# One recurrent layer pair on one core: POOL's setup placed in the written order, the experts' second bias moved to the mix, y copied by ACT, matmuls issued at the start

## The chip, the cores and the metric

The kernel runs on one NeuronCore of one Trainium2 chip. The metric is device time in microseconds (us) from launch to end, the median of some runs. The profile is of one execution; its span is counted from the first recorded instruction to the last. The engines are named as the profile names them: PE (matrix engine), PEld (its weight loads), DVE (vector), ACT (scalar, functions by table), POOL (GpSimd) and SP (issues most DMAs).

## The reference, cut to what matters

Input x has 4 batches of 512 tokens with 128 features. Two layers follow, each `x = x + s * silu(ffn)`, both branches fed by the same layer norm.

```
xn = layernorm(x)
s  = gated attention: silu(xn W_uv + b) -> u, v, base; relu(q k^T / S)^2 v, times u, W_out      (layer 0)
g  = routed experts (8 experts, 4 groups, top 2, hidden 64) + a shared gated unit               (layer 0)
x  = x + s * silu(g)
xn = layernorm(x)
s  = selective scan: sigmoid(conv(xn W1)) -> u; delta = softplus; 16 states per channel,
     h = exp(delta A) h + delta B u;  y = sum_n h_n C_n + u D;  (y * sigmoid(xn W2 + b2)) Wo + bo  (layer 1)
g  = sum over the top 2 of 8 experts of p_e * (relu(xn w1_e + b1_e) w2_e + b2_e),  hidden 512   (layer 1)
x  = x + s * silu(g)
```

p_e is the softmax over all 8 experts, not renormalized over the two that are kept. Therefore the two weighted biases of a token are one product: a row of 8 weights, zero but for the two kept ones, times the 8 x 128 matrix b2.

## The kernel before, in words

One batch of 512 tokens is 4 tiles of 128. The work is cut into some 800 named stages, and the text SCHEDULE (L87) lists them in one order, written out by hand or by a planner. Each engine's program walks the same list and emits what it owns of each stage, so the list sets the order of work on every engine, and of the DMAs that SP issues (cload, xproj, open, slot_y, done). The engines run freely against each other through semaphores. The batches are taken in the order 2, 3, 1, 0; a stage name such as `step.3.15` holds the batch's place in that order and the number of the state.

**Start.** SP issues x, the weights `wa`, three more x, `wb`, `w1c` and two fills of the slot buffers. POOL makes the identity (L481, L483), a zero tile, 12 memsets (L491), 3 iotas (L494) and 6 masks (L498 to L508), and then prepares the convolution taps: it waits for three DMAs and makes `tap_b` (L516), `w1c` (L519) and `skip` (L524). Only then does it enter the list, whose first stage is `stats.0.0`: DVE takes mean and variance (L1044, L1047), POOL makes 1/sqrt (L532, L534), DVE normalizes (`norm`, L1053), PE transposes (`xt`, L783), ACT copies out (L611). Everything else of a batch follows from that.

**Layer 1's scan.** For each batch and each of 16 states: `bcast` (PE, B over the partitions, L926), `decay` (ACT, two Exp, L735), `drive` (DVE, L1255), `step` (DVE, the scan itself over 2 x 512 columns, L1273), `cload` (SP, C over the partitions), `cmul` (POOL, times C, L542), `sum` (PE adds into `p_y` by the identity, L945; for the first three batches POOL adds each pair first, L549). `ring` has 8 buffers, `decay` 3, `cs` 4. `scan_out` (DVE, L1281) and `wo1` end a batch.

**Layer 1's experts.** They run in two groups of two batches. DVE ranks the experts (`rank`, `pick`) and finds each token's place (`route1_slots`). POOL scatters the rows into 23 slots of 128 rows per group by indirect DMAs (`scatter`, L559; four per stage). `open` (SP) starts the loads of weights and rows. For each of the 46 slots: `slot_t` (PE transposes, L974; ACT copies, L743), `slot_h` (4 matmuls, L980; ACT four Relu with the first bias, L750), `slot_y` (4 matmuls into one, L987; DVE adds the second bias on the way out of PSUM, L1329; SP stores the slot). The weights of a slot come as one block of 1156 columns, 128 of which are b2 written out over the 128 partitions. POOL gathers each token's two rows of a batch by 8 indirect DMAs (`gather`, L570), `mix` weights and adds them (DVE, L1335 and L1338; ACT Silu, L757) and `done` multiplies, adds and stores. `gather` of group 1 waits until all of the group's slots are stored.

All matmul stages share 3 PSUM banks in turn: a stage waits until the engine that reads its bank's last tenant (the table CONSUMER) has emptied it.

## Time and profile before

| what | before |
|---|---|
| median of 3 runs | 455.77 us (454.87 to 458.35) |
| profiled execution: its own time | 451.65 us |
| profiled execution: its span | 448.9 us |
| PE, DVE, POOL, ACT busy | 373.3, 364.6, 289.6, 270.4 us |

The profiled execution has 2.75 us around its span, and its time is 4.1 us under the median of the runs. An engine's busy time is the time in which its instructions run; waiting and issuing are not counted. A row that ends in `[.. <- X]` tells how long the engine sat idle ahead of it and what ended that.

### The profile page before, as it was taken

How to read it: one execution, taken by the hardware profiler on the slowest of the kernel's cores; microseconds unless marked ns; L12 is line 12 of the kernel's file. 1: busy time of each engine (PE TensorE's matmuls, PEld its weight loads, DVE VectorE, ACT ScalarE, POOL GpSimd, SP SyncE). 2: the span in 40 equal slices, each digit the busy share in tenths (PEclk: the TensorE clock that was granted, in tenths of full speed). 3: DMA queues.
4: the chain of work that ended last, by engine and by line, in shares of the span. 5: the costliest groups of instructions: out<-in, count | busy, mean ns of one | idle time of the engine just before them, and what ended most of it. 6: DMA issues, size and time to landing. Idle time of an engine off the chain costs nothing.

```text
span 448.9 us, 6006 instructions
## 1 busy us (share of the span) xinstructions
PE 373.3 (83%) x1766; PEld 235.4 (52%) x1766; DVE 364.6 (81%) x505; ACT 270.4 (60%) x526; POOL 289.6 (65%) x200
## 2 busy tenths in 40 slices
PE   0099999879989787999937969999988898999970
PEld 0054844454435343656704748866846675678440
DVE  1154567699998999798999999977999999998455
ACT  1054467987657997295174755577886774676031
POOL 5311100059808597299878884697997998988871
PEclk9999999987999989999976998999999999999996
DMA  8910003012003111122263749988787999688222
GB/s 210 364 41 1 1 0 96 3 23 72 1 16 123 51 49 47 35 66 55 69 242 115 211 157 261 261 246 260 230 270 214 277 309 290 196 244 272 68 67 74
DMA packets 42245, 62.69 MB, mean 140 GB/s; under 512 B 4707, under 2 KB 26467, under 8 KB 42214
## 3 DMA queue, kind: packets, MB, share of 16 engines
q1 hardware_dynamic: 39792, 57.49, 42.1%
q0 software_dynamic: 2048, 4.20, 3.2%
q10 hardware_dynamic: 374, 0.63, 0.5%
q8 instruction: 14, 0.23, 0.2%
q14 instruction: 17, 0.14, 0.1%
HBM read 53.00 MB, written 9.31 MB: 139 GB/s over the span
## 4 chain that ended last, share of the span: by engine, by line
PE 39%; DVE 24%; POOL 15%; issue 11%; DMA 6%; ACT 3%; SPq 1%; POOLq 0%; DVEq 0%; ACTq 0%
DVE ring L1273 10%; PE p_y L945 6%; POOL ring L542 5%; PE work L822 5%; DVE drive L1255 4%; PE work L898 4%; PE work L980 3%; PE work L987 3%; POOL slot_in L559 3%; PE work L800 3%; DMA wb<-pack_b 3%; POOL ring L549 3%; POOL sq L570 2%; PE work L814 2%; POOL uv L570 1%
## 5 line engine op out<-in xcount | busy, mean ns | idle before, releaser
L542 POOL TENSOR_TENSOR ring<-ring,cs 128x1024 f32<-128x1024 f32 x64 | 151.4, 2383 | 77.8 <-DVE ring L1273 50.5
L1273 DVE TENSOR_TENSOR_SCAN ring<-decay,drive 128x1024 f32<-128x1024 f32 x64 | 146.0, 2281 | 1.3 <-ACT decay L735 0.2
L735 ACT ACTIVATE decay<-delta,neg_a 128x511 f32<-128x511 f32 x128 | 83.4, 725 | 11.1 <-DVE ring L1273 10.9
L1255 DVE TENSOR_TENSOR drive<-du,p_b 128x1024 f32<-128x1024 f32 x64 | 78.4, 1225 | 4.4 <-PE p_b L926 2.9
L945 PE MATMUL p_y<-ring,ident 128*128 128x512 f32 x160 | 78.2, 617 | 2.6 <-POOL ring L549 2.4
L592 ACT ACT_TABLE_LOAD x38 | 48.8, 1283 | 27.0 <-PE work L889 10.7
L549 POOL TENSOR_TENSOR ring<-ring 128x1024 f32<-128x1024 f32 x24 | 56.6, 2363 | 0.7
L945 PEld LDWEIGHTS p_y<-ring,ident 128*128 128x128 f32 x160 | 29.8, 198 | 32.0 <-issue 27.2
L559 POOL DMA_INDIRECT slot_in<-XN,pos x32 | 32.5, 1015 | 19.2 <-DVE pos L1322 10.7
L926 PE MATMUL p_b<-bcs,pick_state 96*128 96x512 bf16 x64 | 25.6, 400 | 20.5 <-DVE drive L1255 20.3
L750 ACT ACTIVATE region<-work,region 128x128 f32<-128x128 f32 x108 | 30.5, 378 | 17.8 <-PE work L980 15.9
L980 PE MATMUL work<-region 128*128 128x128 f32 x216 | 28.9, 280 | 2.6 <-DVE region L1329 1.8
L987 PE MATMUL work<-region 128*128 128x128 f32 x216 | 29.1, 279 | 2.3 <-ACT region L750 2.0
L750 ACT ACTIVATE region<-work,early 128x128 f32<-128x128 f32 x76 | 21.6, 368 | 14.6 <-PE work L980 12.6
L987 PEld LDWEIGHTS work<-region 128*128 128x128 f32 x216 | 26.6, 191 | 6.3 <-ACT region L750 4.0
L822 PE MATMUL work<-sq,uv 128*128 128x512 f32 x64 | 29.0, 598 | 0.2 <-ACT g L696 0.2
L980 PEld LDWEIGHTS work<-region 128*128 128x128 f32 x216 | 26.4, 193 | 4.8 <-DVE region L1329 2.4
L898 PE MATMUL work<-XNT,w1c 128*128 128x512 f32 x64 | 28.9, 594 | 0.0
L783 PE MATMUL work<-ident,XN 128*128 128x128 f32 x32 | 5.8, 312 | 22.8 <-DVE XN L1053 22.7
L743 ACT ACTIVATE region<-work 128x128 f32<-128x128 f32 x46 | 12.7, 286 | 19.6 <-PE work L974 14.0
L800 PE MATMUL work<-XNT,wa 128*128 128x512 f32 x40 | 22.6, 661 | 1.8 <-ACT XNT L611 0.8
L987 PE MATMUL work<-early,region 128*128 128x128 f32 x152 | 21.5, 287 | 2.2 <-ACT region L750 1.6
(189 smaller groups left out, 599.8 us busy)
## 6 DMA issues: line engine op xcount, KB each, us to landing
cs<-c_rows SPq DMA_DIRECT2D x64, 256.0 KB, 4.0
region<-experts SPq DMA_DIRECT2D x27, 578.0 KB, 5.4
early<-experts SPq DMA_DIRECT2D x19, 578.0 KB, 5.1
slot_in<-region SPq DMA_DIRECT2D x2, 1472.0 KB, 16.6
region<-slot_in SPq DMA_DIRECT2D x46, 64.0 KB, 4.6
slot_out<-region SPq DMA_DIRECT2D x46, 64.0 KB
X<-x SPq DMA_DIRECT2D x4, 256.0 KB, 9.1
out<-X SPq DMA_DIRECT2D x4, 256.0 KB, 2.3
```

What stands on the lines that cost most here:

```text
L542: pool.tensor_tensor(ring[:, g % N_RING], ring[:, g % N_RING], c, ALU.mult)\
L549: pool.tensor_tensor(ring[:, g % N_RING], ring[:, g % N_RING], ring[:, (g - 1) % N_RING], ALU.add)\
L592: act.preload_act_table_set(name)
L735: ins = act.activation(decay[:, g % N_DA, h, 1:S], delta[:, i % 2, h, 1:S], ACT.Exp, scale=neg_a[:, h, n:n + 1])
L750: ins = act.activation(hT[m % 2][:, c, :], bank(item)[:, c * P:(c + 1) * P], ACT.Relu, bias=wst[m % N_W][:, X_B1 + c:X_B1 + c + 1])
L822: ins = pe.matmul(dst[:, :], v[:, m, h * P:(h + 1) * P], sq[:, m, :], start=(m == 0), stop=(m == TB - 1))
L898: pe.matmul(dst[:, :], w1c[:, k, h * P:(h + 1) * P], XNT1[:, k:k + S], start=(k == 0), stop=False)
L945: ins = pe.matmul(p_y[:, h, :], ident[:, :], ring[:, g % N_RING, h, :], start=False, stop=(n == NS - 1))
L980: ins = pe.matmul(dst[:, c * P:(c + 1) * P], wst[m % N_W][:, X_W1 + c * P:X_W1 + (c + 1) * P], xgT[m % 2], start=True, stop=True)
L987: ins = pe.matmul(dst[:, 0:D], hT[m % 2][:, c, :], wst[m % N_W][:, X_W2 + c * D:X_W2 + (c + 1) * D], start=(c == 0), stop=(c == HC - 1))
L1255: dve.tensor_tensor(drive[:, :, :], du[:, i % 2], p_b[:, :].unsqueeze(1).broadcast_to([P, HV, S]), ALU.mult)\
L1273: dve.tensor_tensor_scan(ring[:, g % N_RING].rearrange("p h t -> p (h t)"), decay[:, g % N_DA].rearrange("p h t -> p (h t)"), drive[:, :, ...
```

## The change

Five things are changed.

1. POOL makes only the identity, the zero tile and `minus_half` ahead of the list. The other memsets, the iotas and the masks are a stage `consts`, the work on the taps is a stage `taps`; in the new list they stand behind the four `stats.0.x` and behind `norm.0.3`.
2. b2 leaves the experts' block (1156 to 1028 columns) and the slot's way. A new DMA brings a 32 x 512 matrix with b2 four times on its diagonal into a spent part of `wb`; SP issues it at `open.0`. `pick` writes the token's 8 weights (`w8`). Two stages per batch, `wt` (PE transposes 4 tiles of weights to 32 x 128, ACT copies) and `wb` (one matmul of 512 columns, ACT copies into XN), give the weighted biases of a batch; `mix` adds the two gathered rows to them.
3. `slot_y` leaves PSUM by an ACT copy in place of DVE's addition.
4. PE issues 22 matmuls of the identity with itself ahead of its first stage.
5. SCHEDULE is another order of the same stages and the new ones. It begins with `v0` ahead of `base`, and puts `gather.2.0` between `cmul.3.13` and `cmul.3.14`, where it stood behind `cmul.3.15`.

```
-X_W1, X_W2, X_B1, X_B2, X_END = 0, 512, 1024, 1028, 1156
+X_W1, X_W2, X_B1, X_END = 0, 512, 1024, 1028
-stats.0.0 norm.0.0 stats.0.1 xt.0.0 base.0 v0.0.0 v0.0.1 logits.0.0 norm.0.1 u0.0.0 u0.0.1 score.0.0 sh_gate.0
+stats.0.0 norm.0.0 xt.0.0 v0.0.0 v0.0.1 stats.0.1 base.0 u0.0.0 logits.0.0 u0.0.1 norm.0.1 sh_gate.0 score.0.0
+stats.0.2 stats.0.3 xt.0.1 score.0.1 sh_up.0 norm.0.2 score.0.2 score.0.3 consts logits.0.1 base.1 attn.0.0
+attn.0.1 norm.0.3 sh_out.0 xt.0.2 taps wout.0 x1.0 xt.0.3 stats.1.0 score.1.0 u0.1.0 logits.0.2 v0.1.0 sh_gate.1
...
+drive.3.14 slot_h.45 cmul.3.12 slot_y.43 slot_y.44 slot_y.45 wt.2 bcast.3.14 step.3.14 sum.3.6 sum.3.7 mix.0
+decay.3.15 cload.3.15 gate1.3.1 sum.3.8 sum.3.9 cmul.3.13 drive.3.15 gather.2.0 bcast.3.15 cmul.3.14 sum.3.10
+sum.3.11 mix.1 step.3.15 sum.3.12 sum.3.13 scan_out.3 wt.3 sum.3.14 sum.3.15 wo1.2 wb.2 done.0 done.1 cmul.3.15
+wb.3 wo1.3 mix.2 gather.3.0 done.2 mix.3 done.3
...
-    "rank1": "dve", "count0": "dve", "count1": "dve", "slot_t": "act", "slot_h": "act", "slot_y": "dve",
+    "rank1": "dve", "count0": "dve", "count1": "dve", "slot_t": "act", "slot_h": "act", "slot_y": "act",
+    "wt": "act", "wb": "act",
+WARM = 22
...
                 if kind == "open":
                     if m == 0:
+                        wait_filled(sp, ("pair_in",))
+                        sp.dma_start(b2_diag, bias_rows).then_inc(b2_in, 16)
...
+            pool.memset(minus_half[:, :], -0.5).then_inc(const_set, 1)
             for item in order:
                 kind = item[0]
+                if kind == "consts":
+...
+                elif kind == "taps":
+...
...
+                elif kind == "slot_y":
+                    m = item[1]
+                    wait_filled(act, item)
+                    if m >= 3:
+                        act.wait_ge(y_out[m % 3], 16 * (m // 3))
+                    act.activation(ysb[m % 3], bank(item)[:, 0:D], ACT.Copy).then_inc(taken, 1)
+                elif kind == "wt":
+                    i = item[1]
+                    wait_filled(act, item)
+                    act.activation(w8T[:, i, :], bank(item)[0:TB * E, 0:P], ACT.Copy).then_inc(taken, 1)
+                elif kind == "wb":
+                    i = item[1]
+                    g = group_of(i)
+                    wait_filled(act, item)
+                    act.wait_ge(scattered[g], 16 * GT[g] * TOPK)
+                    act.activation(XN[:, tiles(i), :], bank(item)[:, :].rearrange("p (t d) -> p t d", t=TB), ACT.Copy)\
+                        .then_inc(taken, 1)
...
             pe.wait_ge(const_made, 1)
+            for n in range(WARM):
+                pe.matmul(work[BANKS - 1][:, 0:P], ident[:, :], ident[:, :], start=True, stop=True)
...
+                elif kind == "wt":
+                    i = item[1]
+                    pe.wait_ge(w8_ready, NG)
+                    pe.transpose(dst[0:TB * E, 0:P], w8[:, tiles(i), :].rearrange("p t e -> p (t e)"), ident[:, :])\
+                        .then_inc(filled, 1)
+                elif kind == "wb":
+                    i = item[1]
+                    wait_emptied(pe, ("wt", i))
+                    pe.wait_ge(b2_in, 16)
+                    pe.matmul(dst[:, :], w8T[:, i, :], b2_diag, start=True, stop=True).then_inc(filled, 1)
...
+                        if l:
+                            dve.tensor_tensor(w8[:, ts, :], tmp8[:, ts, 0, :], tmp8[:, ts, 1, :], ALU.add)\
+                                .then_inc(w8_ready, 1)
+                            dve.wait_ge(w8_ready, g + 1)
...
-                elif kind == "slot_y":
-                    m = item[1]
-                    wait_filled(dve, item)
-                    if m >= 3:
-                        dve.wait_ge(y_out[m % 3], 16 * (m // 3))
-                    dve.tensor_tensor(ysb[m % 3], bank(item)[:, 0:D], wst[m % N_W][:, X_B2:X_END], ALU.add)\
-                        .then_inc(taken, 1)
                 elif kind == "mix":
                     i = item[1]
                     dve.wait_ge(gathered[i], 16 * TB * TOPK)
+                    wait_emptied(dve, ("wb", i))
                     for t in range(tiles(i).start, tiles(i).stop):
-                        ins = dve.tensor_scalar(yk[0][:, t, :], yk[0][:, t, :], wgt[1][:, t, 0:1], None, ALU.mult)
+                        ins = dve.scalar_tensor_tensor(XN[:, t, :], yk[0][:, t, :], wgt[1][:, t, 0:1],
+                                                       XN[:, t, :], ALU.mult, ALU.add)
```

In the second loop of `mix` and in its Silu, XN stands likewise where `yk[0]` stood.

## Rows read from the trace of the kernel before

**Rows 1.** Busy us of each engine in stretches of the span, granted clock, DMA.

```profile
0.00:22.00 22.00, 0.00 (x0) 0.00 (x0) 2.84 (x17) 1.51 (x2) 10.33 (x34) 1.00 0.95 286
22.00:32.00 10.00, 8.95 (x27) 5.78 (x28) 5.06 (x22) 4.65 (x7) 1.25 (x2) 1.00 0.21 62
32.00:80.00 48.00, 48.00 (x170) 25.44 (x169) 29.40 (x84) 28.22 (x45) 3.78 (x6) 1.00 0.08 23
...
88.00:291.00 203.00, 172.62 (x766) 104.07 (x767) 192.00 (x239) 132.65 (x226) 143.70 (x74) 0.92 0.34 102
291.00:417.00 126.00, 117.93 (x690) 85.70 (x689) 113.09 (x108) 90.38 (x236) 111.77 (x67) 1.00 0.83 253
```

**Rows 2.** Timeline of the first 32 us: start, duration, engine, line.

```profile
1.24 0.29 POOL L483 TENSOR_SCALAR_AFFINE_SELECT ident<-ident 128x128 f32<-128x128 f32 x1 [0.24 <-POOL ident L481]
...
6.17 0.38 DVE L1047 BATCH_NORM_AGGREGATE mv<-stat 128x2 f32<-128x6 f32 x4
...
16.49 2.34 POOL L519 TENSOR_TENSOR w1c<-w1c,wb 128x1024 f32<-128x1024 f32 x1 [5.24 <-DMA w1c<-conv_rows]
...
19.49 0.23 POOL L532 TENSOR_SCALAR rstd<-mv 128x4 f32<-128x4 f32 x1
19.81 1.04 POOL L534 TENSOR_TENSOR rstd<-rstd,minus_half 128x4 f32<-128x4 f32 x1
20.89 1.11 DVE L1053 TENSOR_SCALAR XN<-X,mv,rstd 128x128 f32<-128x128 f32 x4 [14.35 <-POOL rstd L534]
```

**Rows 3.** PE's timeline from 20 us on.

```profile
22.15 1.09 PE L783 MATMUL work<-ident,XN 128*128 128x128 f32 x4 [22.15 <-DVE XN L1053]
24.02 2.05 PE L800 MATMUL work<-XNT,wa 128*128 128x512 f32 x2 [0.78 <-ACT XNT L611]
...
31.58 1.02 PE L814 MATMUL work<-early 128*128 128x512 f32 x2
32.44 1.02 PE L800 MATMUL work<-XNT,wa 128*128 128x512 f32 x2
```

**Rows 4.** DMA issues: size of each, median us to landing.

```profile
region<-experts SPq DMA_DIRECT2D x27, 578.0 KB, 5.4
...
wa<-pack_a SPq DMA_DIRECT2D x1, 648.0 KB, 6.5
```

**Rows 5.** Groups of instructions: busy us, mean ns, idle ahead.

```profile
L542 POOL TENSOR_TENSOR ring<-ring,cs 128x1024 f32<-128x1024 f32 x64 | 151.4, 2383 | 77.8 <-DVE ring L1273 50.5 <-DMA cs<-c_rows 27.0
...
L743 ACT ACTIVATE region<-work 128x128 f32<-128x128 f32 x46 | 12.7, 286 | 19.6 <-PE work L974 14.0 <-PE work L980 5.6
...
L1329 DVE TENSOR_TENSOR region<-work,region 128x128 f32<-128x128 f32 x27 | 7.6, 282 | 8.9 <-PE work L987 8.8
...
L1329 DVE TENSOR_TENSOR region<-work,early 128x128 f32<-128x128 f32 x19 | 5.3, 279 | 1.7 <-PE work L987 1.7
...
L1338 DVE SCALAR_TENSOR_TENSOR sq<-uv,wgt,sq 128x128 f32<-128x128 f32 x16 | 4.6, 347 | 0.1
...
L1335 DVE TENSOR_SCALAR sq<-sq,wgt 128x128 f32<-128x128 f32 x16 | 3.5, 311 | 0.4 <-DMA uv<-slot_out,pos 0.4
```

**Rows 6.** DVE's timeline: the first scan step, one mask product twice.

```profile
88.77 2.29 DVE L1273 TENSOR_TENSOR_SCAN ring<-decay,drive 128x1024 f32<-128x1024 f32 x1
...
148.68 0.40 DVE L1016 TENSOR_TENSOR cmp_b<-cmp_b,before 128x512 bf16<-128x512 bf16 x1
...
263.10 2.47 DVE L1016 TENSOR_TENSOR cmp_b<-cmp_b,before 128x512 bf16<-128x512 bf16 x1
```

**Rows 7.** POOL's timeline: group 1's first scatter, the last gathers.

```profile
262.64 2.63 POOL L542 TENSOR_TENSOR ring<-ring,cs 128x1024 f32<-128x1024 f32 x1 [2.15 <-DMA cs<-c_rows]
...
291.38 1.00 POOL L559 DMA_INDIRECT slot_in<-XN,pos  x1 [3.37 <-DVE pos L1322]
...
419.95 1.26 POOL L570 DMA_INDIRECT sq<-slot_out,pos  x1 [0.16 <-issue]
...
439.53 0.94 POOL L570 DMA_INDIRECT uv<-slot_out,pos  x1 [0.30 <-issue]
```

233 lines of the change are left out of this document (119 added, 114 removed).

## The prediction

> **What bounds the kernel now.** I read the table of stretches first [rows 1]. Its first 22 us hold no PE work at all; then, from 32 to 80 us, PE is busy 48.00 of 48.00 us; from 88 to 291 DVE is busy 192 of 203; from 291 to 417 three engines are near full, PE 117.9, DVE 113.1 and POOL 111.8 of 126 (POOL's own issuing is not in that: each indirect DMA of 0.96 us is followed by 0.30 us). So the kernel has four parts in a row with different bounds, and a saving counts only in the part whose bound it takes off.
>
> The timeline of the start says why PE is idle [rows 2]: the mean and variance are ready at 6.17 + 0.38 = 6.55, but POOL makes the root at 19.49, since it first walks its setup, whose last piece starts at 16.49 when a DMA has landed. DVE has waited 14.35 us. PE's rows show that its first matmuls are slow [rows 3]: base's two records take 2.05 us, the same shape at 32.44 takes 1.02. The column of the granted clock says 1.00 (2.4 GHz) all along [rows 1], yet a doubled duration is what 1.2 GHz gives; I go by the durations.
>
> For the parts behind, I counted the stages of both orders between marks. The mark I use is the first scatter of group 1, 291.38 [rows 7]: it ended POOL's wait for DVE's `pos`, and behind it POOL walks scatters, 36 products and pair sums of 2.38 us [rows 5] and the gathers almost without a gap. The last gather ends at 440.47, that is 149.1 us after the mark; 8.4 us follow to the end of the span (landing, mix, Silu, done, store).
>
> **The change part by part.**
>
> *POOL's setup.* The root can start at 6.6 in place of 19.49: 12.9 us earlier, if what comes next is there. `wa` has landed by 1.3 + 6.5 = 7.8 [rows 4], and PE's first transpose would come at 22.15 - 12.9 = 9.2. The setup itself (some 8.5 us of POOL time without its waits) lies in a stretch where POOL is busy 3.78 of 48 us [rows 1], and its consumers (masks, w1c) come behind some 30 us of PE work, so I cost it at nothing. If that cover is gone, a DVE instruction that needs `const_made` waits for as much as 8.5 us. Gain 12.9.
>
> *22 matmuls.* The identity is made at 1.5 [rows 2]. A matmul of 512 columns starts 0.86 us after its like (31.58 to 32.44) [rows 3], so one of 128 takes an estimated 0.215 us, or 0.43 at half clock: 22 of them end between 6.2 and 11.0, against 9.2 when the first transpose is ready. The first slow record of PE is at 22.15 and the last at about 27.5, 5.3 us on; with 5.3 us at the low clock here too, 12 go slowly and 10 fast, and the end is at 9.0: no delay (worst case 1.8). What they save is on the path: 0.5 of the transposes' 1.09 and 1.0 of base's 2.05 [rows 3]. With `v0` ahead of `base`, the table load for Silu also runs beside PE work; I take 2.4 us in all for clock and order, between 1.5 (clock alone) and 3.5. After this PE's 48 us of full work follow with the same stages (54.5 us of PE work stand ahead of `softplus.0` in both orders), so this shift of 15.3 us arrives whole at the scan.
>
> *From the scan's start to the mark, DVE is the bound.* Ahead of the mark the old order has 12 `slot_y` additions, which are gone (0.28 us each [rows 5], 3.4 us), and the new one adds `w8` twice (an estimated 0.3 each, from the 0.28). All the rest of DVE's work there is the same set; 3.4 us of it have only moved ahead of `step.0.0`, which stood at 88.77 [rows 6]. Net gain 2.8. Bounds: 0, if ACT, which gets the copies, makes DVE wait for `decay` instead; 9, if DVE's idle time in that stretch (11 us) halves too. The mark then comes at 291.4 - 15.3 - 2.8 = 273.3.
>
> *From the mark to the end, POOL is the bound.* 34 more additions leave DVE (9.5 us), and its waits for PE's matmuls ahead of them with them: 8.9 + 1.7 us over all 46 [rows 5]. But POOL has the same 85.5 us of products and sums (36 x 2.38) and the same 48 indirect DMAs, 16 + 32, of 1.27, 61 us: 146.5 of the 149.1 us. At most 2.6 us can be won. ACT takes over 46 copies of 0.286 us, as its copy of the same shape shows [rows 5]: 13.2 us over all, into idle time (ACT is busy 90.4 of 126 [rows 1]).
>
> *The end of POOL's work.* `gather.2.0` waits until all slots are stored. POOL has 121 us of work between mark and that stage in the new order, where it stood behind two more products before. In the trace POOL went from its last product straight into the third gather at 419.95 [rows 7], 128.6 after the mark; the last slot had landed by then. PE's work up to `slot_y.45` stays at 108 us in both orders. With the same pace POOL therefore stands idle at `gather.2.0` for up to 128.6 - (121 + 2.6) = 5 us, with `cmul.3.14` and `cmul.3.15` queued behind it, for which `scan_out.3` waits. As the slots no longer wait for DVE, I take 2.5 (0 to 7).
>
> *Bias and mix.* PE gets four transposes and four 512-column matmuls, an estimated 4 us, most of them beside POOL's bound: nothing. `mix` has scalar_tensor_tensor where it had tensor_scalar: 347 ns against 311 [rows 5], four times in the last mix, on the path: 0.14, which I round up to 0.2. The weights' block shrinks from 578 to 514 KB; it lands 5.4 us after issue [rows 4] and is asked for 5 slots ahead: nothing, or a gain below 1 by less traffic. Two more table loads of ACT (40 against 38) fall into its idle time. ACT's copy of `wb` waits for a group's scatters, which were long done.
>
> **Sum:** -12.9 - 2.4 - 2.8 + 2.5 + 0.2 = -15.4 us. The profiled execution would go from 451.65 to 436.3 (2.75 us around its span included), its span from 448.9 to 433.5. It lay 4.1 us below the median; on the median, 455.8 - 15.4 = 440.4.
>
> A rule on DVE and POOL bears on the middle part. The trace shows it first: the same product of two bf16 tiles took 0.40 us at 148.68 and 2.47 at 263.10 [rows 6], when POOL had a 2.63 us product running from 262.64 [rows 7]. The Trainium skill, "SBUF — State Buffer", section "Who interferes with whom", says that a DVE instruction with two SBUF inputs and a GpSimd one that reads SBUF share a port pair under an exclusive lock, and that the loser waits for the whole instruction; the trace agrees. By it every POOL instruction that the change moves in among DVE's work can hold DVE for its length.
>
> **The rivals.**
>
> *The pair's lock falls otherwise.* The new order parts `rank.1.1.1` to `rank.1.1.4` by scan steps. In the old one two products met POOL at 2.1 us each above the free price, in the stretch where DVE bounds. If none meets it, and the 11 us of DVE's idle time there halve as well, 4 + 5.5 us more are won: 440.4 - 9.5 = 431. That is the case for a larger gain, and 425 its end. For it: the free price at 148.68; against: POOL is busy 143.7 of 203 us, so a hit is likelier than not.
>
> *The early start is partly given back.* DVE, POOL or the cs loads wait in the front or the middle at stages that the new order moved: POOL waited 27.0 us for `cs` in the old order [rows 5], and the SP queue walks the same list. If a third of the 15.3 us goes so, and the stall at `gather.2.0` is at its 7, the time is 455.8 - 15.4 + 5 + 4.5 = 450; 445 to 451 stands for this case.
>
> *Within 1%.* The shift arrives at the mark but the slots' row is the true bound of the rest: PE at 117.9 of 126 gets 4 us more, and the DMA share of 0.83 [rows 1] doesn't let weights come sooner. Then the 18 us at the mark shrink to under 4: 452 to 460.
>
> *ACT becomes the bound (slower).* ACT walks the list in order, and each copy of `slot_y` holds it until four matmuls that need its own Relu are done: four at the estimated 0.215 us and their latency, about 1.0 us, so up to 1.3 us a slot with the copy, and 3.0 where a 1.72 us pair of sums stands before them on PE. ACT has 35.6 us free in 291:417 for 34 slots, 1.05 us per slot. Held for 1.3 it loses 8 us; from 1.05 + 15.4/34 = 1.5 us per slot the whole gain is gone; at 1.8 it is 34 x 0.75 = 25 us late, 440.4 + 25 = 465. For it: ACT waited 19.6 us ahead of its slot copies already [rows 5]. Against: the list puts a next slot's transposes and Relus between.
>
> **How the numbers follow.** Forecast (434 to 445): 0.50. Larger gain (425 to 434): 0.18. Partly given back (445 to 451): 0.16. Within 1%, 451.2 to 460.3, which is about what a measurement of this kernel can tell from no change: 0.09. Slower: 0.07. The range takes the forecast's own, most of the two beside it: 429 to 450, which leaves out about 0.2. Faster by over 1%: 0.50 + 0.18 + 0.16 = 0.84; within 0.09; slower 0.07.
>
> **What would show each step.** Root: POOL's scalar ahead of the root at 6.6 and PE's first transposes at 9.2 with four in 0.6 us. Clock: base's matmul at 1.02, not 2.05. Front: the first scan step near 88.77 + 3.4 - 15.3 = 77, PE without a gap from 17 on. Middle: group 1's first scatter near 273. End: POOL idle at most 5 us ahead of the third gather, the last gather's end near 425 in a span of 433. It is wrong if the first scatter is above 280, if ACT's copies stand on the chain of waits, or if POOL has gaps of over 10 us behind the mark.

## The result, and the profile after

| | before | after |
|---|---|---|
| median of 4 runs each | 455.32 us (451.08 to 458.35) | 437.56 us (434.56 to 439.16) |
| profiled execution: time, span | 451.65, 448.9 us | 438.77, 437.0 us |
| PE, DVE, POOL, ACT busy | 373.3, 364.6, 289.6, 270.4 us | 380.8, 362.1, 290.1, 284.6 us |

The ratio of the times is 0.9632, 95% interval 0.9534 to 0.973. The medians lie 17.8 us apart, the two profiled spans only 11.9 us: executions of one and the same program scatter by about 1%, and before was profiled near its fast end, after near its slow end. What goes with the scatter is told at the end. Executions over 1.5% above the fastest of the same kernel, here the one of 458.35 us, are left out of every ratio; by the ratio the gain is some 17 us. All stage times below are of single profiled executions, so a difference of 1 or 2 us in one stretch can be scatter.

I cut both spans at the marks that the prediction used. Every number is a start or an end in the profile; "middle" runs from the first scan step to group 1's first scatter, "behind the mark" from there to the end of the last gather's issue.

| stretch | before | predicted | after | what after adds to the span |
|---|---|---|---|---|
| first transpose starts | 22.15 | 9.2 | 9.30 | -12.85 |
| first transpose to first scan step | 66.62 | 67.8 | 67.72 | +1.1 |
| middle | 202.6 | 196.4 | 203.2 | +0.6 |
| behind the mark | 149.1 | 151.6 | 146.8 | -2.3 |
| last gather to the end | 8.4 | 8.6 | 10.0 | +1.6 |
| span | 448.9 | 433.5 | 437.0 | -11.9 |

The stretches of after, against [rows 1] (stretch, length, then busy us and records of PE, PEld, DVE, ACT, POOL, granted clock, DMA share, GB/s):

```profile
0.00:9.30 9.30, 7.71 (x44) 7.71 (x45) 2.85 (x16) 1.51 (x2) 2.16 (x10) 1.00 0.72 197
...
19.00:67.00 48.00, 48.00 (x167) 25.09 (x166) 30.64 (x78) 28.59 (x45) 12.55 (x30) 1.00 0.20 63
...
77.02:280.21 203.19, 167.22 (x750) 102.48 (x751) 191.42 (x213) 135.82 (x238) 142.06 (x73) 0.90 0.34 102
...
280.21:427.03 146.82, 140.38 (x765) 96.81 (x763) 116.23 (x93) 101.63 (x278) 130.62 (x84) 1.00 0.68 207
```

PE's 48 us without a gap begin at 19 in place of 32. DVE's busy time in the middle is 191.4 us, where it was 191.7 in the like stretch of before, though work has left it. The start, against [rows 2]: POOL makes the root at 6.72 instead of 19.49, and the scan's first step stands at 77.02.

```profile
6.72 0.24 POOL L545 TENSOR_SCALAR rstd<-mv 128x4 f32<-128x4 f32 x1 [4.99 <-DVE mv L1089]
...
77.02 2.29 DVE L1319 TENSOR_TENSOR_SCAN ring<-decay,drive 128x1024 f32<-128x1024 f32 x1
```

PE's rows, against [rows 3]: 44 records of the added matmuls end at 1.59 + 7.88 = 9.47, and four transposes take 0.64 where they took 1.09.

```profile
1.59 7.88 PE L794 MATMUL work<-ident 128*128 128x128 f32 x44 [1.59 <-POOL ident L493]
9.30 0.64 PE L815 MATMUL work<-ident,XN 128*128 128x128 f32 x4
10.72 1.97 PE L840 MATMUL work<-wa,XNT 128*128 128x256 f32 x8 [0.78 <-ACT XNT L624]
```

Groups of after, against [rows 5] (busy us, mean ns, idle ahead with its releasers). L1329's 46 additions of DVE are gone, L771 is ACT's copy in their place; PE's wait of DVE has moved to `drive`:

```profile
L1301 DVE TENSOR_TENSOR drive<-du,p_b 128x1024 f32<-128x1024 f32 x64 | 78.5, 1226 | 16.2 <-PE p_b L958 14.7
...
L771 ACT ACTIVATE region<-work 128x128 f32<-128x128 f32 x46 | 12.9, 282 | 12.0 <-PE work L1029 10.6 <-DMA slot_out<-region 0.9
```

POOL's end, against [rows 7]: the mark is at 280.21, the third gather waits 1.45 us for the last slot, and the last gather is issued at 426.09.

```profile
280.21 1.01 POOL L572 DMA_INDIRECT slot_in<-XN,pos  x1 [5.06 <-DVE pos L1368]
...
402.55 0.99 POOL L583 DMA_INDIRECT sq<-slot_out,pos  x1 [1.45 <-DMA slot_out<-region]
...
426.09 0.94 POOL L583 DMA_INDIRECT uv<-slot_out,pos  x1 [0.31 <-issue]
```

### The profile page after: what moved, and what is told of

The parts are those of the page before. It is cut to its first block, busy times and chain, and to the rows that moved or that the text cites. A ratio compares the mean times of both kernels' runs of the same rounds, so it can differ in the third digit from the quotient of the medians.

```text
span 437.0 us, 6149 instructions
## 1 busy us (share of the span) xinstructions
PE 380.8 (87%) x1822; PEld 243.9 (56%) x1822; DVE 362.1 (83%) x461; ACT 284.6 (65%) x582; POOL 290.1 (66%) x200
## 3 DMA queue, kind: packets, MB, share of 16 engines
HBM read 50.05 MB, written 9.31 MB: 136 GB/s over the span
## 4 chain that ended last, share of the span: by engine, by line
PE 42%; DVE 20%; POOL 16%; issue 12%; DMA 4%; ACT 3%; SPq 1%; DVEq 0%; POOLq 0%; ACTq 0%
DVE ring L1319 9%; PE p_y L977 6%; POOL ring L555 6%; DVE drive L1301 4%; PE work L1029 4%; PE work L1022 4%; PE work L854 4%; POOL ring L562 3%; PE work L930 3%; POOL slot_in L572 3%; PE work L832 3%; DMA slot_out<-region 2%; PE work L846 2%; POOL sq L583 2%; PE work L794 2%
## 5 line engine op out<-in xcount | busy, mean ns | idle before, releaser
L748 ACT ACTIVATE decay<-delta,neg_a 128x511 f32<-128x511 f32 x128 | 84.4, 721 | 8.6 <-DVE ring L1319 4.5
L977 PE MATMUL p_y<-ring,ident 128*128 128x512 f32 x160 | 79.6, 628 | 3.0 <-POOL ring L562 2.2
L545 POOL TENSOR_SCALAR rstd<-mv 128x4 f32<-128x4 f32 x8 | 1.8, 229 | 69.0 <-DVE mv L1089 69.0
L572 POOL DMA_INDIRECT slot_in<-XN,pos x32 | 32.4, 1013 | 18.5 <-DVE pos L1368 10.1
L763 ACT ACTIVATE region<-work,region 128x128 f32<-128x128 f32 x108 | 30.6, 372 | 10.5 <-PE work L1022 9.4
L1022 PE MATMUL work<-region 128*128 128x128 f32 x216 | 30.8, 292 | 0.8 <-ACT region L756 0.6
L1029 PE MATMUL work<-region 128*128 128x128 f32 x216 | 29.7, 284 | 1.6 <-ACT region L756 0.8
L1029 PEld LDWEIGHTS work<-region 128*128 128x128 f32 x216 | 27.3, 197 | 5.9 <-ACT region L763 2.3
L1022 PEld LDWEIGHTS work<-region 128*128 128x128 f32 x216 | 28.4, 205 | 3.6 <-ACT region L756 1.0
L958 PEld LDWEIGHTS p_b<-bcs,pick_state 96*128 96x128 bf16 x64 | 6.6, 103 | 31.2 <-DVE drive L1301 27.6
L1029 PEld LDWEIGHTS work<-early,region 128*128 128x128 f32 x152 | 19.8, 199 | 4.7 <-ACT region L763 3.2
```

The lines of the kernel that those rows point to most:

```text
L572: pool.indirect_dma_start(slot_in[g].rearrange("s p d -> (s p) d"), bass.IndirectOffsetOnAxis(ap=pos[:, k, t:t + 1], axis=0), XN[:, t, :], ...
L748: ins = act.activation(decay[:, g % N_DA, h, 1:S], delta[:, i % 2, h, 1:S], ACT.Exp, scale=neg_a[:, h, n:n + 1])
L763: ins = act.activation(hT[m % 2][:, c, :], bank(item)[:, c * P:(c + 1) * P], ACT.Relu, bias=wst[m % N_W][:, X_B1 + c:X_B1 + c + 1])
L977: ins = pe.matmul(p_y[:, h, :], ident[:, :], ring[:, g % N_RING, h, :], start=False, stop=(n == NS - 1))
L1022: ins = pe.matmul(dst[:, c * P:(c + 1) * P], wst[m % N_W][:, X_W1 + c * P:X_W1 + (c + 1) * P], xgT[m % 2], start=True, stop=True)
L1029: ins = pe.matmul(dst[:, 0:D], hT[m % 2][:, c, :], wst[m % N_W][:, X_W2 + c * D:X_W2 + (c + 1) * D], start=(c == 0), stop=(c == HC - 1))
```

## The experiments

Each ratio is against the kernel before, run on the same chip beside it. Three chips were used; the median of before was 456.7, 455.5 and 454.5 us on them, so medians of two other kernels can be compared to about 1 us only. The marks of all kernels, in us of their profiled executions:

| kernel | first transpose | first scan step | middle | behind the mark | to the end | span | time, median | ratio |
|---|---|---|---|---|---|---|---|---|
| before | 22.15 | 88.77 | 202.6 | 149.1 | 8.4 | 448.9 | 455.3 | |
| after | 9.30 | 77.02 | 203.2 | 146.8 | 10.0 | 437.0 | 437.6 | 0.963 |
| setup alone | 9.31 | 75.93 | 205.4 | 150.5 | 8.4 | 440.3 | 443.9 | 0.981 |
| setup first | 23.13 | 92.41 | 200.3 | 147.7 | 9.8 | 450.2 | 454.5 | 1.001 |
| no first matmuls | 9.31 | 78.98 | 203.0 | 148.7 | 11.3 | 442.0 | 442.3 | 0.970 |
| short products, new order | 9.22 | 76.96 | 188.5 | 143.3 | 11.8 | 420.5 | 422.3 | 0.930 |
| short products, old order | 9.29 | 76.65 | 193.6 | 148.1 | 9.1 | 427.5 | 429.0 | 0.944 |
| two pairs fewer | 9.23 | 78.04 | 203.2 | 149.0 | 10.0 | 440.2 | 439.9 | 0.967 |
| ACT copies, old order | 9.29 | 76.09 | 203.8 | 160.6 | 9.1 | 449.6 | 452.2 | 0.994 |
| bias at mix, ACT copies, old order | 9.23 | 74.47 | 206.7 | 163.8 | 13.0 | 458.0 | 460.0 | 1.015 |
| bias at mix, DVE copies, old order | 9.23 | 76.16 | 208.0 | 153.7 | 10.7 | 448.6 | 451.5 | 0.993 |
| third gather last | 9.28 | 77.01 | 201.5 | 158.3 | 8.8 | 445.6 | 447.3 | 0.983 |
| no second bias | 9.33 | 77.01 | 203.3 | 146.1 | 8.9 | 435.3 | 435.0 | 0.956 |
| tail by tile | 9.54 | 77.22 | 201.5 | 150.9 | 7.0 | 436.6 | 436.4 | 0.959 |

### 1. POOL's setup alone, in the kernel before

```
-xt.0.1 score.0.1 stats.0.2 score.0.2 stats.0.3 sh_up.0 norm.0.2 base.1 score.0.3 norm.0.3 attn.0.0 attn.0.1
+xt.0.1 score.0.1 stats.0.2 score.0.2 stats.0.3 consts sh_up.0 norm.0.2 base.1 score.0.3 norm.0.3 taps attn.0.0
+attn.0.1
```

with the setup's code moved into these two stages, as in the change.

> The kernel before with POOL's setup alone moved: two stages in the old order, one behind stats.0.3 (memsets, iotas, masks), one behind norm.0.3 (taps); nothing else is changed. My theory: the root starts 12.9 us earlier, PE's first matmuls stay slow as in the old kernel, the front is bound by PE and the shift arrives whole: 455.3 - 12.9 = 442.4 us (439 to 446), span near 436. Rival (given back later): the parts behind, timed for the old start, wait for DMAs or for each other and return a third or more: 447 to 451.

Measured: ratio 0.9805 (0.972 to 0.9891). The first transpose came 12.84 us earlier and the first scan step 12.84 us earlier: the cover held, nothing was lost on 54 us of PE work. Behind it the middle took 2.8 us longer and the stretch behind the mark 1.4. The middle has the same order and the same DVE work as before, but DVE's busy time is 194.2 against 191.7 us; one row explains most of that. The setup-alone kernel's DVE timeline has this mask operation twice, once free and once held, that is, running on for as long as a POOL instruction beside it:

```profile
249.70 2.86 DVE L1017 TENSOR_TENSOR cmp_b<-sc 128x512 bf16<-128x512 f32 x1
262.37 0.69 DVE L1014 TENSOR_TENSOR cmp_b<-sc 128x512 bf16<-128x512 f32 x1
```

In before both took 0.69. A shift of 12.8 us made one more DVE instruction meet a POOL one, for 2.2 us. So in the profiled pair 4.2 of the 12.8 us are given back, 2.2 of them by this hold; by the medians, 455.3 and 443.9, it is 1.4. The rival that part of the early start is given back is seen in the old order, and its size is open between these.

### 2. The whole change, with the setup ahead of the list again

```
-stats.0.0 norm.0.0 xt.0.0 v0.0.0 v0.0.1 stats.0.1 base.0 u0.0.0 logits.0.0 u0.0.1 norm.0.1 sh_gate.0 score.0.0
-stats.0.2 stats.0.3 xt.0.1 score.0.1 sh_up.0 norm.0.2 score.0.2 score.0.3 consts logits.0.1 base.1 attn.0.0
-attn.0.1 norm.0.3 sh_out.0 xt.0.2 taps wout.0 x1.0 xt.0.3 stats.1.0 score.1.0 u0.1.0 logits.0.2 v0.1.0 sh_gate.1
+consts taps stats.0.0 norm.0.0 xt.0.0 v0.0.0 v0.0.1 stats.0.1 base.0 u0.0.0 logits.0.0 u0.0.1 norm.0.1 sh_gate.0
+score.0.0 stats.0.2 stats.0.3 xt.0.1 score.0.1 sh_up.0 norm.0.2 score.0.2 score.0.3 logits.0.1 base.1 attn.0.0
+attn.0.1 norm.0.3 sh_out.0 xt.0.2 wout.0 x1.0 xt.0.3 stats.1.0 score.1.0 u0.1.0 logits.0.2 v0.1.0 sh_gate.1
```

> The new kernel with its setup stages put back at the head of the list, nothing else changed. My theory: the root is late again by 11.5 to 13 us and everything with it: 437.6 + 12.5 = 450 us (447 to 453), that is 0.984 to 0.994 of before. Rival: the new order hides the late start in part, because its own bound lies behind; then under 445.

Measured: ratio 1.0007 (0.997 to 1.0043). All of the rest together, the order, ACT's copies, the bias and the first matmuls, is worth nothing that can be seen without the moved setup. With it, the rest is worth some 6 us: 443.9 for setup alone, 437.6 for after. Part of that is the first matmuls, which can't help here: they end at 8.18, PE then idles until 23.13, and its first four transposes take 1.11 us again, at a granted clock of 0.50, the 1.2 GHz level, from 23.13 to 28.50. So without the root there is no gain, the root alone gives some 11 of the 17.8 us of medians, and the two parts don't simply add up. In its profile the first scan step stands 3.6 us behind that of before: 3.4 us of work that the new order takes ahead of it and 1 us of a later root, against some help from `v0`. From the scan on it wins 2.3 us in the middle and 1.4 behind the mark over before, and loses 1.4 at the end; after does likewise to setup alone, with 2.2, 3.7 and 1.6.

### 3. Without the first 22 matmuls

```
-WARM = 22
+WARM = 0
```

> The new kernel with WARM = 0, nothing else changed. My theory: the first matmuls of PE take twice their time again, xt 0.5 us and v0 and base 1 us more, on the path of a front that PE bounds: first scan step at 77.0 + 1.5 to 2.5, time 437.6 + 1.5 to 2.5 = 439 to 440. Rival: the slow matmuls lie beside the table load and the additions of DVE; first scan step within 0.7 us of 77.0 and time the same.

Measured: ratio 0.9704 (0.9584 to 0.9825). PE's rows of this kernel, against those of after above: four transposes 1.09 us instead of 0.64, and four 256-column records 2.05 us instead of eight in 1.97.

```profile
9.31 1.09 PE L815 MATMUL work<-ident,XN 128*128 128x128 f32 x4 [9.31 <-DVE XN L1095]
11.18 2.05 PE L840 MATMUL work<-wa,XNT 128*128 128x256 f32 x4 [0.78 <-ACT XNT L624]
```

The first scan step came 1.96 us later. That is the effect, read at the place where it arises; the 5.0 us between the spans and 4.8 between the medians are within what executions of one program scatter.

### 4. POOL's products short, in either order

```
-pool.tensor_tensor(ring[:, g % N_RING], ring[:, g % N_RING], c, ALU.mult)
+pool.tensor_tensor(ring[:, g % N_RING, :, 0:64], ring[:, g % N_RING, :, 0:64], c[:, :, 0:64], ALU.mult)
```

and the pair sums likewise; the other 448 columns of each half are left out. In the new order:

> The new kernel with POOL's products with C and its pair sums on 64 of 512 columns per half (the rest of the products is left out), the scatters and gathers whole; every wait stays. If POOL bounds behind group 1's first scatter, as predicted, that part (146.8 us) shrinks until the next bound, PE with 140 us of work or DVE with 117: to 140 to 143 us; ahead of it DVE, which bounds there, loses its collisions with POOL's long products: bf16 copy of 16 rows from 1.6 us mean back to 0.3, first compare from 1.7 to 0.7, and 4 us or more come off the 203.2 us between first scan step and that scatter. Sum: 427 to 433 us. Rival (DVE's and PE's own work fills that part, POOL is only full): no more than 2 us behind the scatter. Rival (no port conflict): the middle stays at 203.

In the old order, on top of setup alone:

> The run with the setup alone (old order, DVE adds the bias) with POOL's products and pair sums on 64 of 512 columns per half (the rest of the products is left out). It gives the middle of the old order without collisions on the shared port. In the new order that stretch, first scan step to group 1's first scatter, fell from 203.2 to 188.5 us. My theory: DVE's own work there is 3.4 us (stages moved ahead of the first step) + 12 x 0.2 (slot_y from start to start) - 0.5 (w8) = 5.3 us more in the old order: 193.8 us (192 to 196), so that 9 to 13 us of the old order's 205.4 were collisions too, against 14.7 in the new. Rival (the new order's middle is held by its waits for PE and ACT, not by the port): above 198 us. Time near 430.

Measured: ratios 0.9301 (0.9199 to 0.9402) and 0.9442 (0.9372 to 0.9512). The middle of after was shown above; here are the others, each from its own profile. Before:

```profile
88.77:291.38 202.61, 173.00 (x767) 104.26 (x768) 191.68 (x239) 132.26 (x227) 143.70 (x75) 0.92 0.34 102
```

Setup alone:

```profile
75.93:281.36 205.43, 172.16 (x767) 103.94 (x768) 194.18 (x239) 132.34 (x227) 143.85 (x74) 0.91 0.33 101
```

Short products in the new order:

```profile
76.96:265.46 188.50, 161.24 (x750) 97.27 (x751) 179.87 (x213) 135.19 (x238) 43.65 (x72) 0.95 0.35 109
```

Short products in the old order:

```profile
76.65:270.23 193.58, 166.34 (x767) 99.39 (x768) 184.39 (x239) 132.01 (x227) 44.48 (x74) 0.95 0.35 107
```

The third number with a count is DVE's. In the new order its instructions are the same 213 with short products as without, and they take 11.6 us less; in the old order they are the same 239, and take 9.8 less than in setup alone and 7.3 less than in before. Only POOL's instructions were shortened (a product from 2.37 to 0.47 us), so these are, as an estimate, the times for which POOL holds DVE. DVE's own work without them is 184.4 us in the old order and 179.9 in the new one: 4.5 less. The holds were 7.3 us in before and 11.6 in after: 4.3 more. That is why the middle didn't get shorter: -4.5 of work, +4.3 of holds and +0.8 of idle time make the +0.6. After's DVE timeline has three places that are held, and below them two products of group 1's ranking, both held in before (2.47 us in [rows 6], the other 2.45), both free now:

```profile
205.12 2.90 DVE L1283 COPY bcs<-ge 16x512 bf16<-16x512 bf16 x1
...
220.49 4.87 DVE L1155 TENSOR_TENSOR lg<-lg,red 128x64 f32<-128x64 f32 x1
...
233.69 2.74 DVE L1054 TENSOR_TENSOR cmp_a<-sc 128x512 bf16<-128x512 f32 x1
...
269.89 0.41 DVE L1058 TENSOR_TENSOR cmp_b<-cmp_b,before 128x512 bf16<-128x512 bf16 x1
...
272.54 0.40 DVE L1061 TENSOR_TENSOR cmp_a<-cmp_a,cmp_b 128x512 bf16<-128x512 bf16 x1
```

With short products the first three take 0.28, 0.22 and 0.69 us. POOL's timeline of after beside them:

```profile
205.51 2.36 POOL L555 TENSOR_TENSOR ring<-ring,cs 128x1024 f32<-128x1024 f32 x1
...
220.63 2.35 POOL L562 TENSOR_TENSOR ring<-ring 128x1024 f32<-128x1024 f32 x1
222.92 2.35 POOL L555 TENSOR_TENSOR ring<-ring,cs 128x1024 f32<-128x1024 f32 x1
...
233.54 2.35 POOL L562 TENSOR_TENSOR ring<-ring 128x1024 f32<-128x1024 f32 x1
```

DVE's 4.87 us end at 225.36, and POOL's sum and product, one straight behind the other, at 225.27: an instruction of 0.22 us was held for two of POOL's. The copy ends at 208.02, POOL's product at 207.87. A copy of 16 x 512 elements pays the same as a large product. The copy has one input, and is held all the same; the Trainium skill, "SBUF — State Buffer", section "Who interferes with whom", counts copies in DVE's fast modes among those that take the shared port pair, and the trace agrees (2.90 against 0.28 us).

Behind the mark the short products won only 3.5 us (146.8 to 143.3), though POOL's busy time there fell from 130.6 to 62.2. In the old order they won 2.4 (150.5 to 148.1). PE works 140.4 of after's 146.8 us there: it stands right behind POOL as the bound. I had counted POOL alone.

### 5. Two pair sums fewer on POOL

```
-PAIRED = set(range(24))
+PAIRED = set(range(22))
```

> The new kernel with PAIRED = range(22) in place of range(24): the last two pairs of states of the third batch (steps 44 to 47) are added by PE, not by POOL first. Takes 2 x 2.36 = 4.7 us from POOL and gives PE 2 x 1.72 = 3.4 us, both behind group 1's first scatter. If POOL is the bound there: 2 to 4 us less, 434 to 436 us. If PE is: up to 3.4 us more, 438 to 441.

Measured: ratio 0.9666 (0.956 to 0.9772). Behind the mark 149.0 us against 146.8; POOL's busy time fell from 130.6 to 126.0, PE's rose from 140.4 to 143.2. Taking work from POOL and giving it to PE won nothing: the stretch grew by 2.2 us where PE's busy time grew by 2.8. The medians, 439.9 and 437.6, are too near to tell more.

### 6. ACT's copies in the old order

The bias is left out here: the copy is all that `slot_y` does.

```
-"slot_t": "act", "slot_h": "act", "slot_y": "dve",
+"slot_t": "act", "slot_h": "act", "slot_y": "act",
...
-dve.tensor_tensor(ysb[m % 3], bank(item)[:, 0:D], wst[m % N_W][:, X_B2:X_END], ALU.add)
+act.activation(ysb[m % 3], bank(item)[:, 0:D], ACT.Copy)
```

> The run with the setup alone (old order, 443.9 us) plus one edit: slot_y leaves PSUM by an ACT copy; the experts' second bias is left out of the computation altogether, so nothing of wt, wb or the new mix is in it. It parts the copy's engine from all else. Theory A (ACT held by the copies, the slower rival of the prediction): in the old order ACT waits at each copy for PE and the scan's decays come late; 450 to 458 us, with over 10 us more between group 1's first scatter and the last gather (150.5 us with the setup alone). Theory B (the bias stages as placed by hand in the old order held ACT and DVE, the copies cost nothing): 440 to 445 us, DVE relieved.

Measured: ratio 0.9942 (0.9895 to 0.999); against setup alone the median is 8.3 us higher and the stretch behind the mark 10.1 us longer. With setup alone DVE waited for PE ahead of its additions, 11.0 us in 9 times behind the mark. With ACT's copies in the same order that wait has gone to ACT, and POOL waits for scan steps (total us, times, longest):

```profile
ACT region L761 <- PE work L996: 10.5, 11, 1.7
...
POOL ring L545 <- DVE ring L1282: 8.2, 4, 4.7
```

This looks like theory A, but it is only the smaller part. DVE's timeline of this kernel shows where the time goes:

```profile
313.86 2.29 DVE L1282 TENSOR_TENSOR_SCAN ring<-decay,drive 128x1024 f32<-128x1024 f32 x1 [3.24 <-ACT decay L738]
...
317.76 10.30 DVE L1244 TENSOR_TENSOR bc<-bc,bcs 16x512 f32<-16x512 f32 x1
...
329.55 2.29 DVE L1282 TENSOR_TENSOR_SCAN ring<-decay,drive 128x1024 f32<-128x1024 f32 x1
```

and the same three rows with setup alone:

```profile
311.07 2.28 DVE L1276 TENSOR_TENSOR_SCAN ring<-decay,drive 128x1024 f32<-128x1024 f32 x1
...
315.50 0.68 DVE L1238 TENSOR_TENSOR bc<-bc,bcs 16x512 f32<-16x512 f32 x1
...
317.88 2.28 DVE L1276 TENSOR_TENSOR_SCAN ring<-decay,drive 128x1024 f32<-128x1024 f32 x1
```

Counted from each kernel's mark (279.86 and 281.36), the first of these steps is 4.3 us late and the next one 13.2. Up to the first it is ACT: it waited 1.68 and 0.62 us ahead of two copies, with the decays behind them. Between the two it is one addition of 16 x 512 elements, 10.30 us in place of 0.68. POOL was in a row of four long instructions beside it, to 327.51, and the addition ended at 328.06:

```profile
318.24 2.36 POOL L545 TENSOR_TENSOR ring<-ring,cs 128x1024 f32<-128x1024 f32 x1
320.55 4.66 POOL L552 TENSOR_TENSOR ring<-ring 128x1024 f32<-128x1024 f32 x2
325.18 2.33 POOL L545 TENSOR_TENSOR ring<-ring,cs 128x1024 f32<-128x1024 f32 x1
...
334.62 7.97 POOL L545 TENSOR_TENSOR ring<-ring,cs 128x1024 f32<-128x1024 f32 x3 [7.11 <-DMA cs<-c_rows]
```

With setup alone the addition ran beside POOL's scatters, and the same four began at 320.02, when it was over. POOL itself is 3.1 us late at 334.62, for the C rows, whose loads stand in SP's list behind what waits for ACT's copies; then it waits for the late steps, 4.7 us in the longest wait, and from there on it is 10.1 us late to its last gather. So an estimate from these rows is 3 to 4 us for ACT's copies and the rest, 6 to 7, for the hold into which they pushed one small instruction. A run of this kernel with short products, which would part the two, was not made.

### 7. The rest of the change in the old order

The code of after with before's order; `wt` and `wb` had to be placed by hand (`wt.0` to `wt.3` behind `slot_y.31`, `slot_y.36`, `slot_y.45` and `wo1.2`; `wb.0` to `wb.3` behind `slot_y.33`, `slot_y.38`, `sum.3.9` and `sum.3.15`). With ACT's copies:

> The new kernel's code with the OLD order of the stages (consts and taps as in the run with the setup alone, wt and wb put in behind slot_y.31, 33, 36, 38, slot_y.45, sum.3.9, wo1.2 and sum.3.15). Against the run with the setup alone it has the first matmuls, the bias at the mix and the slots' copy by ACT. My theory: DVE is relieved of 46 additions, but POOL bounds behind the first scatter of group 1; 1 to 4 us less than the setup alone, 437 to 442 us. Rival (DVE bounds everywhere): its 9 to 12 us of additions and some waits come off whole: 431 to 434 us. Rival (ACT held by the copies): more than the setup alone, over 445 us.

and with a DVE copy in its place:

```
-act.activation(ysb[m % 3], bank(item)[:, 0:D], ACT.Copy).then_inc(taken, 1)
+dve.tensor_copy(ysb[m % 3], bank(item)[:, 0:D]).then_inc(taken, 1)
```

> As the run before it (new code, old order, bias at the mix), but slot_y leaves PSUM by a DVE copy at the place in DVE's program where the addition stood. It parts the copy's engine from the bias. My theory: DVE's copy costs what its addition did, some 0.2 us a slot from start to start, and DVE waits for PE as before: 1 to 4 us more than with ACT's copies, 440 to 444 us, with group 1's first scatter about 2.5 us later (12 copies of 0.2). Rival (DVE bounds everywhere): 9 us or more above the ACT run.

Measured: ratios 1.0152 (1.0076 to 1.0228) and 0.9925 (0.988 to 0.997). With ACT's copies the stretch behind the mark is 10.1 us longer here too (163.8 against 153.7), and the same addition is held again: 10.31 us at 319.11, against 0.68 with DVE's copies; the steps around it are 4.3 and 13.2 us late as in 6. With the same operations and the other order the time is 437.6 in place of 460.0. How much of these kernels' loss is my placing is not settled: in the second, ACT waits 12.5 us in four `wb` copies, which in after take 7.8 in three.

### 8. The third gather behind all products

```
-decay.3.15 cload.3.15 gate1.3.1 sum.3.8 sum.3.9 cmul.3.13 drive.3.15 gather.2.0 bcast.3.15 cmul.3.14 sum.3.10
+decay.3.15 cload.3.15 gate1.3.1 sum.3.8 sum.3.9 cmul.3.13 drive.3.15 bcast.3.15 cmul.3.14 sum.3.10 sum.3.11
...
+gather.2.0 wb.3 wo1.3 mix.2 gather.3.0 done.2 mix.3 done.3
```

> The new kernel with gather.2.0 put behind cmul.3.15, where the old order had it; nothing else. In the new kernel POOL stood idle 1.45 us ahead of that gather for the last slot's landing, and DVE's scan_out.3 waited 5.8 us for the sums behind it. My theory: POOL's total is the same, the idle 1.4 us go, but mix.2 comes 5 us later and meets mix.3 at the end: 0 to 2 us slower, 437 to 440, last gather's end 1 us earlier relative to group 1's first scatter (145.5 us), tail longer. Rival (the order of the gathers is what brought the gain at the end): 3 us or more slower.

Measured: ratio 0.9826 (0.9758 to 0.9893), the median 9.7 us above after's, where I expected hardly any difference. POOL's timeline of this kernel:

```profile
402.81 2.37 POOL L555 TENSOR_TENSOR ring<-ring,cs 128x1024 f32<-128x1024 f32 x1 [2.85 <-DVE ring L1319]
414.12 2.34 POOL L555 TENSOR_TENSOR ring<-ring,cs 128x1024 f32<-128x1024 f32 x1 [8.94 <-DVE ring L1319]
```

POOL idles 8.94 + 2.85 us for the last two scan steps, and only then, from 416.61 on, issues 16 gathers in a row. In after the eight issues of `gather.2.0`, 402.55 to 412.48, fill that very time. The place of the gather in POOL's idle time is worth 9.7 us of medians and 8.6 of profiled spans, where I had counted it as a stall.

### 9. Without the second bias

Its matmuls, copies and `w8` are left out; `mix` is a tensor_scalar again.

```
-dve.scalar_tensor_tensor(XN[:, t, :], yk[0][:, t, :], wgt[1][:, t, 0:1], XN[:, t, :], ALU.mult, ALU.add)
+dve.tensor_scalar(XN[:, t, :], yk[0][:, t, :], wgt[1][:, t, 0:1], None, ALU.mult)
```

> The new kernel with the experts' second bias left out of the computation: no w8, wt, wb, and mix with tensor_scalar as before; order otherwise the same. It prices the bias at the mix. Theory (PE and POOL both bound behind the first scatter of group 1, as the run with two pairs fewer showed): PE loses 4 us of work there, 1 to 3 us come off the 146.8 us; with DVE's w8 and the mix 0.5 more: 434 to 437 us. Rival (the prediction: it costs 0.2 us): the same within 1 us.

Measured: ratio 0.956 (0.9497 to 0.9623), 435.0 us. The span is 1.7 us shorter than after's, 1.1 of it at the end (8.9 against 10.0) and 0.7 behind the mark. The bias at the mix costs about 2 us by these numbers and not the 0.2 that I gave it; it stays a small term, near what these runs can tell (the ratios' intervals overlap).

### 10. The tail taken by tile

```
-sum.3.11 mix.1 step.3.15 sum.3.12 sum.3.13 scan_out.3 wt.3 sum.3.14 sum.3.15 wo1.2 wb.2 done.0 done.1 cmul.3.15
-wb.3 wo1.3 mix.2 gather.3.0 done.2 mix.3 done.3
+sum.3.11 mix.1 step.3.15 sum.3.12 sum.3.13 wt.3 wo1.2 wb.2 done.0 done.1 mix.2 sum.3.14 sum.3.15 scan_out.3
+cmul.3.15 done.2 wb.3 wo1.3 gather.3.0 mix.3 done.3
...
+                        if i == LAST:
+                            dve.wait_ge(last_row[group[0] - ts[0]], 16 * TOPK)
```

> A version meant to beat both: the new kernel with mix.3 done tile by tile as the gathers land (four semaphores), and wo1.2, wb.2, mix.2 put ahead of the last sums so that DVE does them while it waits for scan_out.3. Last gather's end to the end of the span is 10.0 us in the new kernel; theory: 7.5 to 8.5 us here, the rest unchanged: 1.5 to 2.5 us off, 435 to 436 us, which is at the edge of what can be told. Rival (the store of the last batch or the Silu chain sets the tail): under 0.5 us.

Measured: ratio 0.9588 (0.9538 to 0.9638), median 436.37 us (435.11 to 438.41). After's end in DVE's timeline: `mix.2` stands behind `wo1.3`, which stands behind `scan_out.3`, so the last mix starts 2.9 us behind the last gather, where it was 1.5 in before.

```profile
419.23 1.22 DVE L1327 TENSOR_TENSOR u<-p_y,g 128x1024 f32<-128x1024 f32 x1 [5.84 <-PE p_y L977]
...
425.51 1.16 DVE L1375 SCALAR_TENSOR_TENSOR XN<-sq,wgt,XN 128x128 f32<-128x128 f32 x4
...
429.88 1.13 DVE L1375 SCALAR_TENSOR_TENSOR XN<-sq,wgt,XN 128x128 f32<-128x128 f32 x4
```

With the tail by tile, three of the four tiles are mixed before the last row lands:

```profile
427.74 0.34 DVE L1381 SCALAR_TENSOR_TENSOR XN<-sq,wgt,XN 128x128 f32<-128x128 f32 x1
...
431.06 0.35 DVE L1381 SCALAR_TENSOR_TENSOR XN<-sq,wgt,XN 128x128 f32<-128x128 f32 x1 [1.00 <-DMA uv<-slot_out,pos]
```

The tail fell from 10.0 to 7.0 us, but the stretch before it grew by 4.1. `scan_out.3` now stands behind the mixes (423.71 against 419.23), but that isn't the reason: 3.4 us of it are there at the start of the third gather (404.42 - 278.68 against 402.55 - 280.21), ahead of every stage that was moved: POOL waited 2.73 us for the last slot in place of 1.45 there, and 2.4 for `cs` in place of 1.3. So the most of it is scatter of executions. The time can't be told from after's; it is the best median of the kernels that leave nothing out.

## Why the prediction was right or wrong, point by point

*The total.* 440.4 us was predicted, 437.6 measured, within the range. The gain was 17.8 us of medians (12 to 21 by the interval) against 15.4. That is nearer than the steps deserve: of the five stretches two held, the middle gave nothing where I had 6.2 us (6.8 us off), the next was off by 4.8 us to the other side, and the end by 1.4. That two of these errors nearly cancel is luck. One of the three signs that I had named for being wrong did appear: the first scatter at 280.21, above 280. Of the others, POOL had no gaps of 10 us behind the mark, and of ACT's copies only one of 0.28 us, the last slot's, stands on the last stretch of the chain ahead of the third gather.

*The root: right.* -12.9 predicted, -12.85 measured, and setup alone gives the same. Without it there is no gain (setup first, 1.0007); with it alone there is 11 of the 17.8 us of medians (setup alone, 0.9805).

*The first matmuls and `v0` first: right.* Predicted 2.4 (1.5 to 3.5) for clock and order together, and 3.4 us of work moved ahead of the scan: +1.0. Measured +1.1. The matmuls alone are worth 1.96 us at the first scan step, where I had 1.5 for them; the order then gave back some 0.4 of the 3.4, where I had 0.9. The matmuls ended at 9.47, not 9.0, and delayed nothing: the first transpose stands at 9.30, as it does without them.

*The middle: the step that failed.* "All the rest of DVE's work there is the same set", so 202.6 would become 196.4 and the mark would stand at 273.3. It stood at 280.21. The count of the work was near: without POOL's holds the new order has 4.5 us less of DVE's work, of which I had put 6.2. For the 1.7 between them there is a cause in before's rows, below: an addition of 0.28 us between `drive` and the scan puts the scan's start 1.34 us behind that of `drive` (247.54 to 248.88), and without one it is 1.26 (240.37 to 241.63). Most of it lies in a gap that is there anyway, so 12 of them are worth about 1 us and not 3.4; priced so, the content would be some 3.8 us, a little under the 4.5 measured. DVE's timeline of before:

```profile
240.37 1.23 DVE L1255 TENSOR_TENSOR drive<-du,p_b 128x1024 f32<-128x1024 f32 x1
241.63 2.29 DVE L1273 TENSOR_TENSOR_SCAN ring<-decay,drive 128x1024 f32<-128x1024 f32 x1
...
247.54 1.23 DVE L1255 TENSOR_TENSOR drive<-du,p_b 128x1024 f32<-128x1024 f32 x1
248.68 0.28 DVE L1329 TENSOR_TENSOR region<-work,early 128x128 f32<-128x128 f32 x1
248.88 2.28 DVE L1273 TENSOR_TENSOR_SCAN ring<-decay,drive 128x1024 f32<-128x1024 f32 x1
```

What I took as fixed was the price of the same set. The holds rose from 7.3 to 11.6 us. I had this as a rival, as a gain of 4 us if none met POOL; the two held instructions in group 1's ranking, 2.1 us each, did become free, as it says, but three others were held for 9.3 us. With 36 products and 16 sums of 2.4 us in 203 us, the sum of the holds is dealt by the whole program, not by the two that I had seen. I had put the net gain of 2.8 between 0 and 9; against 202.6 - 3.4 = 199.2 the 203.2 are a net loss of 4.0, outside these bounds. The term should have had a range of some 5 us to either side.

*Idle time of DVE in the middle.* It was 10.9 us in before and 11.8 in after; 4.5 us of after's is for `p_b`. In the tail-by-tile kernel, with the same order there, the wait for `p_b` is 2.6, and the middle is 201.5. The stretch that differs is told below; PE's granted clock is lower there in after. Of the seven kernels of the table with this order and long products in the middle, four took 203.0 to 203.3 us and three 200.3 to 201.5, so some 3 us of it can be scatter; none comes near 196.4.

*Behind the mark: one bound of two, and the size wrong.* I let the stretch grow by a stall of 2.5 at `gather.2.0` and gave nothing for POOL's 2.6 us of gaps. The stall was 1.45, and of the gaps 1.3 us were left: 146.8 us, where my count of POOL's own work alone was 146.5 (36 x 2.38 is 85.7 and not 85.5, so 146.7). What the 34 additions that left DVE are worth there, no run shows by itself. And not POOL alone closes that stretch: with POOL's work cut to half it still took 143.3 us, and two pair sums given from POOL to PE made it 149.0. The bound that the sum left out, and that stood in a rival only, is PE, which works 140.4 us there.

*The bias and the tail: wrong in size.* +0.2 predicted, +1.6 measured at the end. The kernel without the bias has 1.1 less there; the rest goes with the order of `scan_out.3`, `wo1.3` and `mix.2`, which puts the last mix 2.9 us behind the last gather.

*The slower rival.* It didn't come; its chance was 0.07. In the old order ACT's copies did make the kernel slower, by 10.1 us behind the mark, and the mechanism named is there: ACT waits ahead of its copies (10.5 us in 11 waits), and `decay` and the Relus stand behind it. But that made a step 4.3 us late; the next was 13.2 us late, since one addition was held by four long POOL instructions. The port, which I had priced in the middle alone, made the larger part of the loss. In the new order ACT's waits ahead of its copies are 5.5 us in 8, that addition takes 0.68 us at 312.06, beside scatters, and DVE even waits 9.0 us for one `decay` at 301.87 without any loss, since POOL is not waiting for that step. What I had against the rival was an argument about the order. The order did decide, by ACT's queue and by where the small instructions fell.

*The early start given back.* 0.16 was its chance. Setup alone shows it, 4.2 us in the profiled pair and 1.4 by the medians; in after it can't be parted from the holds.

## What to carry to other kernels

A first instruction that waits behind setup on its in-order engine is worth that whole wait, if the chain behind it is held by nothing else and the setup has idle time to go to: here it came whole at the first scan step, gave some 11 us of medians by itself, and without it the other changes gave nothing. Work taken off DVE beside a busy GpSimd is to be priced with a range as wide as the holds of the stretch (7 to 12 of 203 us here), since any reorder deals them anew; short GpSimd instructions and DVE's busy time measure them. When a kernel gets slower, look first for single instructions that take far longer than their like, and only then at the waits: after 46 copies had gone to ACT the waits pointed at ACT, but a step that was 4.3 us late became 13.2 us late by one DVE addition that POOL held. And where a long row of issues is placed, read which engine idles there: eight gathers moved out of POOL's idle time cost 9.7.
